# Earlier attention product and x transposes on TensorE, x1 normalised on ScalarE, K projection and third split term moved

## The diff under test

TensorE: in each pass the attention output product stands ahead of expert chunk 2, the transposes of `xn2` ahead of expert chunk 5, and the K projection of item b+2 behind the pointwise product of pass b (it stood at the start of the next pass). The normalisation `xn2` goes from VectorE to ScalarE, between expert chunks 2 and 3, as scale and shift; GpSimd computes the shift with two more small operations. ScalarE's first weighted copy into `acc` goes ahead of the second split term. GpSimd computes the third split term `qk_t[2]` behind `cv_lo` and `u`, and its DMAs are issued behind that of the maxima.

```diff
...
                     n = b + 1
                     wait(sp, "st_mm", CHUNKS * b)
-                    for term, ready in ((0, "t0_ready"), (1, "t1_ready"), (2, "t2_ready")):
+                    for term, ready in ((0, "t0_ready"), (1, "t1_ready")):
                         wait(sp, ready, n + 1)
                         for at, t in enumerate(K_TERMS):
                             if t == term:
...
                             mask_k = key_dram[bass.ds(n, 1)].unsqueeze(1).to_broadcast([1, NG, T])
                             sp.dma_start(q_stack[MASK_ROW:MASK_ROW + 1, o], mask_q).then_inc(S["q_stack_in"], 16)
                             sp.dma_start(k_stack[MASK_ROW:MASK_ROW + 1, o], mask_k).then_inc(S["k_stack_in"], 16)
-                if isinstance(b, int) and b == -1:
-                    bias_stack()
                 if live(b):
                     wait(sp, "x1_ready", b)
                     sp.dma_start(xres, a["x_tok"][b]).then_inc(S["xres_in"], 16)
                     wait(sp, "mT_ready", b + 1)
                     sp.dma_start(q_stack[MAX_ROW:MAX_ROW + 3, p], mT).then_inc(S["m_rows_in"], 16)
+                if live(b + 1):
+                    wait(sp, "t2_ready", n + 1)
+                    for at, t in enumerate(K_TERMS):
+                        if t == 2:
+                            sp.dma_start(k_stack[at * DH:(at + 1) * DH, o], qk_t[t][0:64, 2]).then_inc(S["k_stack_in"], 16)
+                    for at, t in enumerate(Q_TERMS):
+                        for half in range(2):
+                            if t == 2 and not (isinstance(n, int) and n == 0):
+                                row = at * DH + half * HALF
+                                sp.dma_start(q_stack[row:row + HALF, o], qk_t[t][:, half]).then_inc(S["q_stack_in"], 16)
+                if isinstance(b, int) and b == -1:
+                    bias_stack()
             pipeline(sp, body)
             sp.wait_ge(S["out_done"], 16 * B)
...
                     g.tensor_tensor(qk_r, qk, qk_t[0], ALU.subtract).then_inc(S["r1_ready"], 1)
                 if M1:
                     wait(pool, "ln2_ve", m1 + 1)
+                    wait(pool, "ln2_mv", 2 * m1 + 2)
                     wait(pool, "xn2_ready", 2 * m1)
+                    settled(pool, "pool_settled")
+                    g.tensor_scalar(neg2, mv2[:, :, 0], -1.0, None, ALU.mult).then_inc(S["ln2_neg"], 1)
                     g.tensor_tensor(rstd2, ve2, minus_half, ALU.pow).then_inc(S["ln2_rstd"], 1)
+                    wait(pool, "ln2_neg", m1 + 1)
+                    wait(pool, "ln2_rstd", m1 + 1)
+                    g.tensor_tensor(shift2, neg2, rstd2, ALU.mult).then_inc(S["ln2_shift"], 1)
+                if M1:
+                    wait(pool, "cv_hi_ready", m1 + 1)
+                    wait(pool, "pw_mm", m1)
+                    g.tensor_tensor(cv_lo, cv, cv_hi.bitcast(F32), ALU.subtract).then_inc(S["cv_lo_ready"], 1)
+                if M1:
+                    wait(pool, "sp_ready", 2 * m1 + 2)
+                    wait(pool, "u_hi_ready", m1)
+                    wait(pool, "u_lo_ready", m1)
+                    g.tensor_tensor(u, z[:, :, 2:T + 2], sp_, ALU.add).then_inc(S["u_ready"], 1)
                 if Fr:
                     wait(pool, "t1_ready", n + 1)
                     wait(pool, "q_stack_in", 16 * Q_DMAS * n)
                     wait(pool, "k_stack_in", 16 * K_DMAS * n)
                     g.tensor_tensor(qk_t[2], qk_r, qk_t[1], ALU.subtract).then_inc(S["t2_ready"], 1)
-                if M1:
-                    wait(pool, "cv_hi_ready", m1 + 1)
-                    wait(pool, "pw_mm", m1)
-                    g.tensor_tensor(cv_lo, cv, cv_hi.bitcast(F32), ALU.subtract).then_inc(S["cv_lo_ready"], 1)
-                if M1:
-                    wait(pool, "sp_ready", 2 * m1 + 2)
-                    wait(pool, "u_hi_ready", m1)
-                    wait(pool, "u_lo_ready", m1)
-                    g.tensor_tensor(u, z[:, :, 2:T + 2], sp_, ALU.add).then_inc(S["u_ready"], 1)
                 if M2:
                     wait(pool, "sq_ready", 2 * m2 + 2)
                     settled(pool, "pool_settled")
...
                 if M2:
                     ys_chunk(b, 0)
                     ys_chunk(b, 1)
+                if M2:
+                    wait(act, "ys_ready", CHUNKS * m2 + 2)
+                    wait(act, "rw_ready", 2 * m2 + 2)
+                    wait(act, "cT_mm", m2)
+                    for q in range(NT):
+                        s.activation(acc[:, q], ys[:, q, 0], ACT.Identity, bias=zero_c[:, 0:1],
+                                     scale=rw[:, p, q, 0:1]).then_inc(S["comb_step"], 1)
                 if Fr:
                     wait(act, "r1_ready", n + 1)
                     wait(act, "t2_ready", n)
...
                                         s.dma_start(q_stack[row:row + HALF, o],
                                                     qk_t[t][:, half]).then_inc(S["q_stack_in"], 16)
                 if M2:
-                    wait(act, "ys_ready", CHUNKS * m2 + 2)
-                    wait(act, "rw_ready", 2 * m2 + 2)
-                    wait(act, "cT_mm", m2)
-                    for q in range(NT):
-                        s.activation(acc[:, q], ys[:, q, 0], ACT.Identity, bias=zero_c[:, 0:1],
-                                     scale=rw[:, p, q, 0:1]).then_inc(S["comb_step"], 1)
-                if M2:
-                    for e in range(2, 6):
+                    ys_chunk(b, 2)
+                if M1:
+                    wait(act, "ln2_shift", m1 + 1)
+                    wait(act, "x1_ready", m1 + 1)
+                    wait(act, "x2T_mm", m1)
+                    for q in range(NT):
+                        s.activation(xn2[:, q], x1[:, o, q], ACT.Identity, bias=shift2[:, q:q + 1],
+                                     scale=rstd2[:, q:q + 1]).then_inc(S["xn2_ready"], 1)
+                if M2:
+                    for e in range(3, 6):
                         ys_chunk(b, e)
                 if M1:
                     wait(act, "x2T_mm", m1 + 1)
...
                         v.bn_stats(st2[:, q], x1[:, o, q]).then_inc(S["ln2_stats"], 1)
                     wait(dve, "ln2_stats", 2 * m1 + 2)
                     wait(dve, "ln2_ve", m1)
-                    wait(dve, "xn2_ready", 2 * m1)
+                    wait(dve, "ln2_shift", m1)
                     settled(dve, "dve_settled")
                     for q in range(NT):
                         v.bn_aggr(mv2[:, q], st2[:, q]).then_inc(S["ln2_mv"], 1)
...
                     maxima(b, 2)
                 if M2:
                     combine(b, p, 0)
-                if M1:
-                    wait(dve, "ln2_rstd", m1 + 1)
-                    wait(dve, "x2T_mm", m1)
-                    for q in range(NT):
-                        v.tensor_scalar(xn2[:, q], x1[:, o, q], mv2[:, q, 0:1], rstd2[:, q:q + 1], ALU.subtract,
-                                        ALU.mult).then_inc(S["xn2_ready"], 1)
                 if A:
                     maxima(b, 3)
                     maxima(b, 4)
...
                         w_k(w_hi, "experts")[:, k, at], w_k(w_lo, "experts")[:, k, at], k == 0, False)
                 bias(e_bank[e % 2], B_EXPERTS + ec * 512, 512).then_inc(S["ex_mm"], 1)
+            def keys(n, h):
+
+                wait(pe, f"ctx_in{h}", 8 * (n - h) + 16)
+                wait(pe, "v_ready", n)
+                wait(pe, "rope_k_step", 3 * n)
+                for k in range(NK):
+                    t.matmul(e_bank[0][:, 0:T], wk[:, k], ctxin[:, h, k], start=(k == 0), stop=(k == NK - 1))
+
             def body(b, p):
                 o = 1 - p
                 A, Fr = live(b), live(b + 1)
...
                 if isinstance(b, int) and b == -1:
                     wait(pe, "xn_ready", 2)
                     transposes(g_bank[0], xn, "xT_mm")
+                    pe.wait_ge(S["wk_in"], 32)
+                    keys(0, 0)
                 if Fr:
-                    wait(pe, f"ctx_in{o}", 8 * (n - o) + 16)
-                    if isinstance(n, int) and n == 0:
-                        pe.wait_ge(S["wk_in"], 32)
-                    if M3:
-                        wait(pe, "ys_ready", CHUNKS * m3 + 7)
-                    wait(pe, "v_ready", n)
-                    wait(pe, "rope_k_step", 3 * n)
-                    for k in range(NK):
-                        t.matmul(e_bank[0][:, 0:T], wk[:, k], ctxin[:, o, k], start=(k == 0), stop=(k == NK - 1))
                     for kt in range(NT):
                         at = e_bank[0][:, T + kt * 64:T + (kt + 1) * 64]
                         for k in range(NK):
...
                     experts(b, p, 1)
                 if A:
                     scores(b, p, 1)
-                if M2:
-                    experts(b, p, 2)
                 if M1:
                     if isinstance(b, int) and b == 1:
                         pe.wait_ge(S["w_lo_ready"], 1)
...
                     for q in range(NT):
```

(19 more changed lines are left out.)

## What the kernel has to compute

```python
x = x + xattn(layernorm(x), ctx, query_mask, kv_mask, w_q, w_k, w_v, w_out)      # softmax attention
x = x + ffn(layernorm(x), ...)
# ffn(x): causal depthwise conv of 3 taps, then
#   xc = silu(pointwise(conv) + pw_b);  x1 = x + xc
#   top 2 of 8 experts by router(x1), softmax weights rw
#   combined = sum_e rw[e] * silu(x1 @ expert_w[e] + expert_b[e])
#   h  = rmsnorm(x1 + combined @ out_w + out_b) * norm_w
#   out = h + gelu(h @ down + b) @ up + b
```

## Baseline

| | before |
|---|---|
| median of 3 runs | 868.05 us (867.21 to 868.39) |
| profiled execution, time / span | 865.92 / 864.1 us |
| busy share: TensorE, weight load, VectorE, ScalarE, GpSimd | 80%, 55%, 61%, 51%, 29% |
| mean granted TensorE clock | 0.934 of full |
| one item in the steady part (same transposed-score step, 403.90 to 451.61 us) | about 47.7 us |
| 410.00 to 420.50 us: busy TensorE / VectorE / ScalarE | 10.50 / 6.71 / 5.90 us |
| 420.50 to 437.00 us: the same | 12.41 / 16.11 / 5.50 us |
| 437.00 to 457.50 us: the same | 17.87 / 9.32 / 15.26 us |

### One profiled run, no edit

How to read it: one execution, slowest core, us unless ns; L and a number is a source line. 1 busy time by engine, 2 the same in 40 slices (tenths; PEclk the granted TensorE clock), 3 DMA queues, 4 the chain that set the end, 5 groups by cost and what they waited for, 6 DMA issues and landing times.

```text
span 864.1 us, 13774 instructions
## 1 busy us (share of the span) xinstructions
PE 689.3 (80%) x4226; PEld 473.6 (55%) x4226; DVE 530.7 (61%) x1124; ACT 440.3 (51%) x695; POOL 252.1 (29%) x403
## 2 busy tenths in 40 slices
PE   2337588888979797988879796979889797979784
PEld 2313345565747475655647574756657474656553
DVE  6444748485766758584857668584847666473531
ACT  1314264746555564647465555646464655556341
POOL 4220222323324142323233142423233241212211
PEclk9658589999999999999999999999999999999786
DMA  6640403041221304040312214040403122000000
GB/s 195 122 85 0 69 17 59 27 66 31 48 50 35 63 17 77 2 70 25 63 32 44 51 28 67 14 60 22 70 25 54 18 38 36 24 2 14 1 13 12
DMA packets 49074, 37.76 MB, mean 44 GB/s; under 512 B 7856, under 2 KB 40016, under 8 KB 48912
## 3 DMA queue, kind: packets, MB, share of 16 engines
q1 hardware_dynamic: 48224, 36.95, 21.6%
q10 hardware_dynamic: 816, 0.39, 0.4%
HBM read 16.98 MB, written 4.21 MB: 25 GB/s over the span
## 4 chain that ended last, share of the span: by engine, by line
PE 42%; DVE 23%; issue 15%; ACT 7%; DMA 5%; POOL 4%; SPq 2%; ACTq 1%; DVEq 1%; POOLq 0%
DVE mx L726 9%; PE e L954 6%; DMA q_stack<-mT 5%; PE e L955 5%; PE e L956 5%; PE g L1021 4%; DVE work L742 4%; ACT work L518 3%; PE sc L1006 3%; PE e L959 2%; DVE work L873 2%; PE g L954 2%; PE g L956 2%; PE g L965 2%; PE g L955 2%
## 5 line engine op out<-in xcount | busy, mean ns | idle before, releaser
L726 DVE TENSOR_REDUCE mx<-sc 128x4 f32<-128x1024 f32 x128 | 151.8, 1213 | 8.7 <-PE sc L989 8.7
L511 ACT ACTIVATE work<-e 128x512 f32<-128x512 f32 x128 | 74.6, 594 | 161.6 <-PE e L959 124.4
L518 ACT ACTIVATE work<-sc 128x1024 f32<-128x1024 f32 x128 | 124.2, 1027 | 20.3 <-PE sc L1006 20.0
L989 PE MATMUL sc<-k_stack,q_stack 97*128 97x256 bf16 x512 | 83.5, 290 | 49.2 <-DVE mx L726 48.9
L954 PE MATMUL e<-w_hi,u_hi 128*128 128x512 f32 x256 | 115.9, 453 | 0.0
L742 DVE SCALAR_TENSOR_TENSOR work<-work,rw 128x256 f32<-128x256 f32 x224 | 109.6, 551 | 9.4 <-ACT work L573 5.2
L1006 PE MATMUL sc<-q_stack,k_stack 100*128 100x512 bf16 x256 | 72.9, 400 | 49.0 <-DMA q_stack<-mT 38.1
L955 PE MATMUL e<-w_lo,u_hi 128*128 128x512 f32 x256 | 102.9, 402 | 0.0
L956 PE MATMUL e<-w_hi,u_lo 128*128 128x512 f32 x256 | 102.5, 400 | 0.0
L989 PEld LDWEIGHTS sc<-k_stack,q_stack 97*128 97x128 bf16 x512 | 46.5, 102 | 75.2 <-DVE mx L726 64.5
L718 DVE TENSOR_TENSOR hT_lo<-e,hT_hi 128x512 fp32r<-128x512 f32 x32 | 22.1, 691 | 82.3 <-ACT hT_hi L522 82.3
(11 more groups left out here) (178 smaller groups left out, 1585.2 us busy)
## 6 DMA issues: line engine op xcount, KB each, us to landing
q_stack<-qk_t SPq DMA_DIRECT2D x186, 64.0 KB
xin<-in_x_tok SPq DMA_DIRECT2D x16, 256.0 KB, 2.7
ctxin<-in_ctx_T SPq DMA_DIRECT2D x16, 256.0 KB, 2.8
xres<-in_x_tok SPq DMA_DIRECT2D x16, 256.0 KB, 4.5
out_y<-work SPq DMA_DIRECT2D x16, 256.0 KB, 2.1
k_stack<-qk_t SPq DMA_DIRECT2D x96, 32.0 KB
work<-in_w_experts SPq DMA_DIRECT2D x1, 2048.0 KB, 9.6
rope_q<-in_rope_q SPq DMA_DIRECT2D x1, 512.0 KB, 4.3
```

Of the source, the lines that this page charges most:

```text
L511: s.activation(ys[:, e % 4].rearrange("p a d -> p (a d)"), e_bank[e % 2], ACT.Silu).then_inc(S["ys_ready"], 1)
L518: s.activation(probs[:, r % 2, 2 * (c % 2):2 * (c % 2) + 2].rearrange("p g n -> p (g n)"), sc[c % 2], ACT.Exp).then_inc(S["exp_ready"], 1)
L726: v.tensor_reduce(mx[:, q, R * g:R * g + R], sc[(c + 1) % 2].rearrange("p (r n) -> p r n", r=R), axis=AX.X, op=ALU.max).then_inc(S["max_re ...
L989: last = t.matmul(sc[(c + 1) % 2][:, r * T:(r + 1) * T], q_stack[0:S_ROWS, p, R * g + r, q * P:(q + 1) * P], k_stack[0:S_ROWS, p, g], star ...
```

## On the chip

The kernel now needs 3.4% less time.

| | before | after |
|---|---|---|
| median of 4 runs | 868.22 us (867.21 to 868.76) | 837.95 us (836.90 to 842.25) |
| ratio, 95% interval | | 0.9662 (0.9627 to 0.9697) |
| profiled execution, time / span | 865.92 / 864.1 us | 836.90 / 835.1 us |
| busy share: TensorE, weight load, VectorE, ScalarE, GpSimd | 80%, 55%, 61%, 51%, 29% | 82%, 57%, 61%, 55%, 31% |
| mean granted TensorE clock | 0.934 | 0.932 |

What follows compares the result with a forecast made beforehand. The prediction saw the limit change within each pass: TensorE, then VectorE, then alternating transposed scores and exponentials. It summed 2.0 us on 14 full passes to 28 us, plus perhaps 1 us at the ends: 839 us, range 829 to 852.

Steps and rivals of the forecast that it cites:

- would start over 2 us earlier in the pass: VectorE, residual sum x1: with the attention product ahead of expert chunk 2, its 2.32 us wait goes and it starts over 2 us earlier.
- VectorE's lighter load would not all arrive: VectorE could gain over 4 us per pass, but z waits on ScalarE behind expert chunk 5; the rest moves 2.0 us earlier.
- the forecast's z: ScalarE, input of the convolution: z starts near 427.0 us against 427.27 before, its first tap at 428.2.
- the two combine steps: VectorE: 2.12 us for two while overlapping GpSimd's third split term; about 0.85 us with that term late.
- the K projection would fit into the wait for the DMA: TensorE: the product, about 0.86 us, fits into the 1.82 us wait for the DMA of the maxima.
- give back 0.35 us: TensorE, start of the pass: moving the K projection away returns only some 0.35 us, as the up product waits for gl_lo.
- the exponential stretch would keep its length: From 437 us on, where transposed scores and exponentials alternate: the length of this stretch does not change.
- the late third term: GpSimd's third split term, computed later, still has some 15 us before its use.
- The sum: Whole kernel: 2.0 us on 14 full passes is 28 us, perhaps 1 us at the ends, giving 839 us.

## Review

### Why the prediction was right

The main cause of the gain is one reordering: TensorE computes the attention output product before expert chunk 2 and not behind it. Done alone in the kernel before, this took the time from 866.84 to 845.64 us, 21.2 us; undone alone in the changed kernel, it gave 20.8 us back (858.72 against 837.95 us). The whole change is worth 30.3 us.

- That x1, the residual sum behind the attention, would start over 2 us earlier in the pass: right but for a little. VectorE's wait ahead of x1 fell from 2.32 to 0.44 us, and the time from the end of the maxima to the next x1 from 31.83 to 29.84 us, 1.99 us; the K projection has a part in that.
- That VectorE's lighter load would not all arrive, since z, the input of the convolution, stands behind expert chunk 5 on ScalarE: right, and this was the step that kept the sum at 2.0 us per pass. VectorE was busy 15.28 of 15.67 us between x1 and the maxima and looked like the limit. It lost 1.67 us of work there and the stretch 0.08 us, because z started 8.50 us behind x1 in place of 6.79; the forecast's z, 427.0 us with x1 some 2 us ahead of 420.48, makes about 8.5. With xn2 alone put back on VectorE the kernel took 835.30 us, no more than with it on ScalarE. With z put ahead of chunk 5's Silu it took 819.27 us with all but the same work on VectorE.
- The normalisation on ScalarE therefore bought nothing that could be measured. The Trainium skill, Perfetto Trace Analysis, under "Optimizing Scalar/DVE Operations", says that offloading work to ScalarE may make sense where VectorE is saturated. Here VectorE was busy 97% of the stretch (15.28 / 15.67), and undoing the offload alone cost nothing: the page's advice did not pay in this kernel, where what VectorE had to wait for next decided.
- That the two combine steps, the weighted sums of expert outputs, would fall from 2.12 to about 0.85 us once the third split term ran later on GpSimd: 0.87 us. Behind them stand waits of 0.74 us for score products and 0.84 us for the first tap, so this may have bought little as well, but no run shows it: with the term alone put back behind the shift, the steps kept their 0.87 us.
- That the K projection would fit into the wait for the DMA and give back 0.35 us: the place was right (the wait went from 1.82 to 0.96 us), the size too small. Put back alone, it cost 0.53 us per pass and, by the medians, 5.3 us in all (843.29 us), with intervals of the ratios that overlap. The term was mis-sized because the wait for gl_lo, the low part that the up product needs, eats the rest: it is 0.37 us, where giving back 0.35 of the product's 0.86 us supposed some 0.5.
- That the exponential stretch would keep its length and the late third term be in time: right. From the first transposed score product to the end of the last exponential it is 12.83 us before and 12.82 after. The trace shows no wait for the term ahead of the next score products; GpSimd has it done near 426.7 us, and they start at 444.2 us.
- The sum: 2.0 us per pass were forecast, 2.14 measured. Eleven passes gave 23.5 of the 29.0 us between the spans, the part ahead of them 5.1 and the part behind them 0.4.

The parts add up roughly: 21 us for the attention product and 5 us for the K projection are 26 of 30 us. Per pass they leave nothing: with the attention product alone moved a pass took 46.02 us, and less the 0.53 us of the K projection, if the two add, that is an estimate of 45.49, against 45.58 measured for the whole change. The rest of the 30 us, outside the eleven passes, is not assigned. The third split term may hold some of it: undone alone it gave a median of 844.21 us, but with intervals of the ratios that overlap, and passes of the same length. The new place of the `xn2` transposes was not tried alone, nor were the moves that lighten VectorE tried alone in the kernel before, where the convolution followed VectorE's own work without a wait.

### What to carry to other kernels

An engine that is busy nearly all of a stretch can lose work there without the stretch getting shorter: ask what it would wait for if its work were shorter, and follow that back through the program order of the other engines. In a pipeline over items, moving a producer ahead of filler work in its own queue can be worth more than moving work between engines. After such a move, look for the next piece that stands behind something it does not need; here that was z behind a Silu of another item, worth 18.7 us more for a change of order alone.

### What the runs showed of the hardware

A VectorE step with both inputs in SBUF and a GpSimd operation held each other up. In the kernel before, GpSimd computed the third split term from 423.46 us on:

```profile
423.46 1.65 POOL L443 TENSOR_TENSOR qk_t<-qk_r,qk_t 128x768 bf16<-128x768 f32 x1
```

The first of two combine steps started 0.21 us later, at 423.67 us, and took 1.72 us; the second started when GpSimd was done, and took 0.47 us. With the term moved, the two took 0.87 us together. With the term put back so that it started 0.53 us after the first of them, the two kept 0.87 us and the GpSimd operation took 1.86 us in place of 1.65. The Trainium skill, SBUF — State Buffer, under "Who interferes with whom", says that a VectorE instruction with two SBUF inputs contends with a GpSimd instruction that reads SBUF, and that the order of issue decides who blocks; these rows agree. The row maximum that ran beside the GpSimd operation kept its 1.22 us; it reads PSUM.
